# Adaptive-norm block on eight cores: the pattern split one step later, the last gate's product moved, larger filler products

### Which function is being tuned?

```python
x = L0_attn_x                                   # (4, 1024, 256)
mod = (_silu(L0_c) @ L0_wmod).reshape(4, 6, 1, -1)
sa, ca, ga, sb, cb, gb = (mod[:, i] for i in range(6))
ga = (2 * (ga >= 0) - 1) * jnp.maximum(jnp.abs(ga), 0.25)     # gb likewise
h = _layernorm(x) * (1 + ca) + sa
x = x + ga * attention(h)       # silu(hWq), silu(hWk), rope, (q k^T * tril) v, gate, layernorm, Wo
h = _layernorm(x) * (1 + cb) + sb
x = x + gb * ffn(h)

def ffn(x):
    a = gelu(einsum('bsd,nd->bsn', x, input_patterns)).mean(axis=1)     # 2048 patterns
    a = keep_top(a, 256)
    p = gelu(a @ process_input_weights.T)                               # 1024
    v, idx = top_k(p, 128)
    agg = einsum('bk,bkd->bd', softmax(v), process_values[idx])         # 128
    o = gelu(agg @ output_input_weights.T)                              # 2048
    v, idx = top_k(o, 256)
    return broadcast(einsum('bk,bkm->bm', v, output_patterns[idx]))     # one row of 256 a sequence
```

### Which lines change?

- The pattern split has 8 pieces in steps 5 to 12 in place of 9 in steps 4 to 12. ScalarE issues its share of a piece at the end of the step before.
- The last gate is no longer spread at step 11 into `ps_s[0]` and copied by VectorE. The product stands behind the last product of the process stage, in place of one filler product, goes to the upper half of `ps_v`, and ScalarE copies it behind the gelu of the process stage. Two waits on `gb_ready` are added and one is taken out.
- The counting rounds have a filler of 256 columns more. Ahead of the last count of the first round of all, which waits for the last gelu sums, four filler products of 512 columns are added.

```diff
-PAT_STEPS = range(4, 13)
+PAT_STEPS = range(5, 13)
+FILL_SUMS = 4
@@ ScalarE, after the gelu of the process stage
                            ACT.Gelu).then_inc(vals_ready, 1)
+            act.wait_ge(gates_ps, 2)
+            act.activation(gb_rows[:], ps_v[:, E:2 * E], ACT.Copy).then_inc(gb_ready, 1)
             act.wait_ge(shifted_ready, 1)
@@ TensorE
-            def spread_last_gate():
-                pe.wait_ge(blocks_ready[0], NT)
-                mm(ps_s[0][:, 0:E], spread[96:96 + B, :], gate_rows[96:96 + B, :]).then_inc(gates_ps, 1)
...
-                if step == FFN_LAG + 1:
-                    spread_last_gate()
...
+            def fill_round():
+                keep_busy(FILL_ROUND)
+                mm(ps_t[:, 0:E], ones_b[:], filler[:, 0:E])
+
             def select(r):
...
                     for piece in range(len(PIECES) - 1):
+                        if n == 0 and piece:
+                            keep_busy(FILL_SUMS)
                         pe.wait_ge(reached_ready, (len(PIECES) - 1) * n + piece + 1)
...
                         pe.wait_ge(diag_ready, 1)
+                        pe.wait_ge(gb_ready, 1)
                         mm(ps_v[:, 0:B], ones_f[0:B, :], pmax_diag[:]).then_inc(pmax_all_ps, 1)
-                    keep_busy(FILL_ROUND)
+                    fill_round()
...
             last.then_inc(proc_ps, 1)
-            keep_busy(1)
+            mm(ps_v[:, E:2 * E], spread[96:96 + B, :], gate_rows[96:96 + B, :]).then_inc(gates_ps, 1)
             pe.wait_ge(part_ready, 1)
@@ VectorE
-                if step == FFN_LAG + 1:
-                    dve.wait_ge(gates_ps, 2)
-                    dve.tensor_copy(gb_rows[:], ps_s[0][:, 0:E]).then_inc(gb_ready, 1)
...
-            dve.wait_ge(gb_ready, 1)
             dve.wait_ge(tail_set, 16 * TAIL_CONSTS)
...
             select(2, oa, oa[:])
+            dve.wait_ge(gb_ready, 1)
```

### What did one profiled run look like?

One profiled execution on the slowest core, in us unless ns is written; L12 is line 12 of the kernel. 1 busy time (PEld: TensorE's weight loads), 2 busy tenths in 40 slices (PEclk: granted clock), 3 DMA queues, 4 the chain that ended last, 5 costly groups with the idle time before them and its releaser, 6 DMA issues.

```text
span 184.7 us, 4530 instructions; the slowest of 8 cores (180.4 to 184.7 us)
## 1 busy us (share of the span) xinstructions
PE 163.2 (88%) x1702; PEld 117.5 (64%) x1711; DVE 111.7 (61%) x398; ACT 85.7 (46%) x240; POOL 42.6 (23%) x77
## 2 busy tenths in 40 slices
PE   6867694999999999999999999999777988878791
PEld 2324484798978989887788888888534434334360
DVE  4248994599898989985251419001177848737733
ACT  3056616477979779795626555545400023110000
POOL 5041302191744738344115410000000000000000
PEclk9999998799999999999999999999999999999879
DMA  6997993003113030330000000000999306980003
GB/s 137 254 247 257 239 266 119 0 5 114 42 75 117 7 114 9 110 113 4 0 0 4 0 2 0 0 0 4 279 284 328 135 4 173 329 296 2 4 4 114
DMA packets 10853, 19.33 MB, mean 105 GB/s; under 512 B 1184, under 2 KB 7888, under 8 KB 10448
## 3 DMA queue, kind: packets, MB, share of 16 engines
q1 hardware_dynamic: 10480, 18.80, 33.5%
q10 hardware_dynamic: 352, 0.25, 0.6%
HBM read 18.52 MB, written 0.52 MB: 103 GB/s over the span
## 4 chain that ended last, share of the span: by engine, by line
PE 70%; DMA 13%; DVE 8%; issue 3%; SPq 2%; ACT 1%; DVEq 0%; ACTq 0%
PE ps_f L797 33%; PE ps_s L797 9%; PE ps_o L797 9%; DMA wmod_sb<-wmod 7%; DMA pat_raw<-pat_t 7%; PE ps_qk L797 6%; DVE reached L1581 4%; PE ps_v L797 4%; PE ps_t L890 3%; PE ps_t L797 2%; PE ps_f L890 2%; DVE flags L1609 2%; PE ps_v L1056 1%; PE ps_qk L890 1%; SPq L505 1%
## 5 line engine op out<-in xcount | busy, mean ns | idle before, releaser
L655 ACT ACTIVATE ps_f<-ps_f 128x512 f32<-128x512 f32 x31 | 18.1, 583 | 21.5 <-PE ps_f L797 21.5
L797 PE MATMUL ps_f<-h_hi,pat_hi 128*128 128x512 f32 x62 | 24.6, 397 | 0.0
L797 PE MATMUL ps_f<-h_hi,pat_lo 128*128 128x512 f32 x62 | 24.2, 391 | 0.0
L797 PE MATMUL ps_f<-h_lo,pat_hi 128*128 128x512 f32 x62 | 24.2, 390 | 0.0
L797 PEld LDWEIGHTS ps_f<-reached,ones_b 128*128 128x128 bf16 x304 | 9.6, 96 | 16.0 <-DVE reached L1581 16.0
L797 PE MATMUL ps_t<-filler,ones_b 128*128 128x512 bf16 x50 | 16.5, 400 | 1.4 <-ACT oa L789 0.5
L797 PE MATMUL ps_f<-reached,ones_b 128*128 128x15 bf16 x304 | 11.6, 171 | 5.0 <-DVE reached L1581 4.8
L559 POOL TENSOR_TENSOR rstd<-var_eps,nhalf 128x1 f32<-128x1 f32 x16 | 8.8, 552 | 28.0 <-DVE var_eps L1236 28.0
L797 PEld LDWEIGHTS ps_f<-h_hi,pat_lo 128*128 128x128 f32 x62 | 11.6, 188 | 2.6
L797 PEld LDWEIGHTS ps_f<-h_hi,pat_hi 128*128 128x128 f32 x62 | 11.6, 188 | 2.4
L797 PEld LDWEIGHTS ps_f<-h_lo,pat_hi 128*128 128x128 f32 x62 | 11.6, 188 | 2.2
(11 more groups left out here) (245 smaller groups left out, 379.1 us busy)
## 6 DMA issues: line engine op xcount, KB each, us to landing
wp_own<-wp_t SPq DMA_DIRECT2D x7, 512.0 KB, 3.4
wp_over<-wp_t SPq DMA_DIRECT2D x1, 2560.0 KB, 12.2
pat_raw<-pat_t SPq DMA_DIRECT2D x1, 2048.0 KB, 12.1
wp_over<-wp_t SPq DMA_DIRECT2D x1, 2048.0 KB, 19.0
outpat_sb<-outpat SPq DMA_DIRECT2D x1, 2048.0 KB, 16.1
wmod_sb<-wmod SPq DMA_DIRECT2D x1, 1024.0 KB, 12.8
wout_sb<-wout_t SPq DMA_DIRECT2D x1, 1024.0 KB, 9.5
wmod_sb<-wmod SPq DMA_DIRECT2D x1, 512.0 KB, 5.9
```

Of the source, the lines that this page charges most:

```text
L655: act.activation(group_bank(n)[:, :], group_bank(n)[:, :], ACT.Gelu, accum_out=acc[:, b, j, half:half + 1]).then_inc(gelu_done, 1)
L797: return pe.matmul(out_ap, lhsT, rhs, start=start, stop=stop, skip_group_check=True)
```

### How long did it take before?

| | us |
|---|---|
| median of the timed runs | 184.54 |
| fastest run | 184.12 |
| the profiled execution, its time | 186.46 |
| its span on the slowest core (core 0) | 184.7 |
| spans of cores 0 to 7 | 184.7, 181.2, 181.0, 181.7, 182.6, 180.4, 184.1, 181.1 |
| granted TensorE clock of cores 0 to 7, mean | 0.981, 0.970, 0.972, 0.981, 0.979, 0.961, 0.959, 0.973 |
| core 0: TensorE busy | 163.2 (88%) |
| core 0: VectorE busy | 111.7 (61%) |
| core 0: ScalarE busy | 85.7 (46%) |
| core 0: GpSimd busy | 42.6 (23%) |

### What did the forecast say?

The prediction took the kernel as bound by the pattern load where the change acts first, then by saturated TensorE. Core 0 would end 4.2 us earlier, but core 6 limits the gain: 184.5 - 3.3 = 181.2 us, range 179.7 to 183.0.

### Did it help?

The kernel now needs 1.4% less time.

| | before | after |
|---|---|---|
| median of the runs, us | 184.63 | 182.8 |
| ratio, with its 95% interval | | 0.986 (0.982 to 0.991) |
| the profiled execution, its time, us | 186.46 | 182.8 |
| its span on the slowest core, us | 184.7 | 181.0 |
| spans of cores 0 to 7, us | 184.7, 181.2, 181.0, 181.7, 182.6, 180.4, 184.1, 181.1 | 179.2, 179.4, 178.2, 181.0, 179.5, 179.3, 179.0, 179.5 |

The kernel is 1.4% faster: 1.8 us by the medians. Executions in which one die fell behind the other at a lower clock, or that took over 1.5% more than the fastest of the same kernel, are left out of every ratio and mean in this text. The two profiled executions lie 3.66 us apart, twice as much, and that of before took 1.9 us more than a median run of the same kernel.

A forecast was written before the change was run, and what follows sets the result against it.

The forecast's parts named there:

- the forecast of 3.3 us: Whole kernel: the slowest core improves by about 3.3 us, since core 6 gains only 2.6 us and ends at 181.5.
- The gate's product: Saturated pipeline, 36 to 132 us: moving the last gate's product gives about 0.6 us; its new place hides in a wait.
- The pattern load: First split piece, core 0: a step later removes 2.33 us of TensorE idle and about 1.3 us of lowered clock; 3.6 us.
- The step that was wrong: Final subtraction for the slowest core: the 3.3 us gain is taken from 184.5 us, giving 181.2 us.
- core 6 set the time at 181.5 us: Slowest core after the change: core 6, at 184.1 us, lost 1.98 us to the load wait, gains 2.6 us.
- A lowered clock among the first tiles: Fold behind the load wait: with no idle the clock should stay up instead of 0.62, about 1.3 us more gained.
- The fillers: Counting rounds and before the last sums: larger fillers fit into waits at full clock, cost no time and gain nothing.
- the forecast's way to a slower time: Fillers overrun VectorE in 24 lowered-clock rounds, 0.2 us each, early gain lost elsewhere: 188.5 us; slower by over 2%, 0.04.

### Why the gain was 1.8 us, and where the forecast of 3.3 us failed

The kernel went from 184.63 to 182.8 us, ratio 0.986. The measured gain has no single cause. Three parts make it up, and the largest and best shown is that of the larger fillers, which hold the clock of TensorE at its full 2.4 GHz in the selections. Taking the fillers out of the changed kernel cost 0.76 us (183.17 against 182.41 us, standard error 0.24) and 0.65 us on the average core. The gate's product, moved, took 0.64 us out of every core's pipeline. The pattern step alone made the kernel 1.27 us faster, but put on top of the other two it gave 0.57 us with a standard error of 0.38. These three figures sum to 2.0 us; all executions together give 184.27 - 182.41 = 1.86 us. The parts are not independent, though: each made alone, the split gained 1.27 us, the fillers 1.21 and the gate's product 0.44, which is 2.9 us. The forecast of 181.2 us, in a range of 179.7 to 183.0, had the direction, and the measured 182.8 us lies near the upper end of the range. That was in part luck: its sum was put together from other terms than the measured one, and without the fillers, to which it gave nothing, the kernel took 183.17 us, outside the range.

**The pattern load: the mechanism was right, the size was not.** The forecast said that ScalarE's wait for the load holds back the activations that free TensorE, 2.33 us of idle time on core 0 and then 1.3 us at a lowered clock, and that both go. In the two traces this happened: between two VectorE instructions ahead of and behind the wait (`gate_step` and the copy of `yb_rows`) core 0 took 14.0 us before and 10.0 after, where the forecast had 3.6 us for it, core 6 took 12.0 and 10.0, and on core 0 the clock behind the wait rose from 0.62 to 1.00. The step that was wrong is the next one: the loss seen in one execution was subtracted from the median time of all. The profiled execution of before took 186.46 us, the median run 184.5. (By the forecast's own spans the step is 184.7 - 181.5 = 3.2 us, not 3.3.) In three profiles of kernels that still split at step 4 (the fillers alone, the gate's product alone, all but the pattern step) ScalarE waited 2.6 us at most in place of 4.5, and TensorE 0.5 us at most in place of 2.33. Between the two profiled executions the forecast's 3.3 us would have been near: 186.46 - 182.8 = 3.66 us.

**Most of ScalarE's wait was never worth anything.** Over the profiles a wait of 4.5 us idled TensorE for 2.3, one of 3.4 for 1.3, one of 2.6 for 0.5, one of 2.4 for 0.3, and those of 2.2 or less for nothing: about 2.1 us are covered by the attention products that TensorE still has. The cost is thus a tail: it hits the cores on which the load lands late. That is where the step shows: the slowest core lay 1.19 ± 0.09 us above the median core in 26 executions with the split moved, and 1.61 ± 0.10 us in 55 without.

**The slowest core changed.** The forecast let core 6 set the time at 181.5 us. After, it was core 3, at 181.0: its start-up ended at 22.6 us against 20.5 to 21.7 on the others, its clock was 0.66 from 18 to 23 us, and in the profile before it had lost nothing to the load. The forecast was right that the gain is cut by a core that does not share it, but looked for it among those of one execution. It also read core 6's 184.1 us as a loss to the load alone: from `yb_rows` to the last sums that core took 98.7 us where a core at full clock took 97.4, and its clock was 0.83 and 0.84 in two stretches of it (the lines are in the last section).

**A lowered clock among the first tiles is still there.** The forecast expected the clock to stay up once the idle time before the fold was gone. On core 0 of the profile after it did. But in another profile of the same changed kernel the clock of core 0 was 0.66 from 20 to 25 us, after TensorE had stood idle 1.9 us for the first `qk_rot`, and the stretch from `gate_step` to `yb_rows` took 11.3 us where the other cores took 9.8 to 10.5. With the fillers alone taken back, core 5 of one execution stood at half clock, 1.2 GHz, for ten microseconds, with TensorE busy all the time and no wait for the pattern load. That stretch took 15.9 us, and the execution 188.68. The first line is of the former core, the other two of the latter:

```profile
20.00:25.00 5.00, 4.88 (x31) 3.66 (x33) 4.22 (x16) 2.69 (x7) 1.39 (x2) 0.66 0.98 363
...
25.00:30.00 5.00, 5.00 (x31) 3.49 (x31) 2.92 (x5) 0.65 (x2) 0.00 (x0) 0.50 0.54 192
30.00:35.00 5.00, 5.00 (x47) 4.69 (x47) 2.04 (x7) 2.23 (x8) 1.11 (x3) 0.50 0.01 2
```

**The gate's product: right.** The forecast gave 0.6 us. `yb_rows` to the last sums fell from 97.4 us or more to 96.8 or 96.9 on every core of four profiled executions with the product moved. In its new place it stands in the wait for `part`: the transposes of `part` started 0.49 us after ScalarE's copy began, against 0.44 us on cores at full clock before. By the slowest core alone this part could not be seen: moved alone it measured 0.997 (0.992 to 1.002). The average core gained 0.76 us, with a standard error of 0.17.

**The fillers: wrong.** The forecast gave them nothing, since a round is as long with them as without. That premise held at full clock: the rounds of the first and the last selection are 1.25 us apart in both, those of the second 1.02, and only TensorE's idle time ahead of the counts shrank. Waits of TensorE in the selections (total us, times, longest), core 1 before and then core 0 after:

```profile
PE ps_f L797 <- DVE reached L1581: 3.4, 13, 0.4
...
PE ps_f L800 <- DVE reached L1576: 1.5, 5, 0.3
```

What it missed is that the kernel before did not run its selections at full clock. Two stretches of core 5 before, then the like of core 0 with only the fillers changed (the clock is the third number from the end):

```profile
125.00:146.00 21.00, 18.24 (x277) 10.12 (x279) 13.12 (x55) 2.46 (x8) 0.00 (x0) 0.95 0.63 221
...
168.00:175.00 7.00, 6.90 (x138) 3.75 (x138) 4.11 (x23) 0.00 (x0) 0.00 (x0) 0.76 0.02 5
...
125.00:146.00 21.00, 19.53 (x289) 11.03 (x294) 13.12 (x55) 2.30 (x8) 0.00 (x0) 1.00 0.66 226
...
168.00:175.00 7.00, 6.54 (x144) 4.10 (x145) 4.11 (x23) 0.00 (x0) 0.00 (x0) 1.00 0.01 2
```

From 125 to 177 us the clock was 0.82 to 0.98 on all 24 cores of the three kernels with the smaller fillers (before, the split alone moved, the gate's product alone moved) and 1.00 on all 32 cores of the four profiles with the larger ones. On 22 of the 24 it stood at half clock, 1.2 GHz, for 2.6 to 10.2 us of that time. The mean clocks of the cores before, 0.959 to 0.981, hinted at it, and the forecast priced them at zero. In the counting rounds themselves a lowered clock costs little: the two fillers of a round took 1.02 us in place of 0.59 on core 0 before, and the next counts came 1.25 us after the last ones all the same. So the forecast's way to a slower time, 0.2 us more in each of 24 rounds, did not come about. (Those 4.8 us would have led to 189.3 us from 184.5, or 188.7 with the gate's 0.6 us, not to 188.5.) A lowered clock costs where TensorE is the limit. The last stage on core 0 before, where the clock was at half, 1.2 GHz, from about 174.4 us to 177.8:

```profile
174.36 1.02 PE L797 MATMUL ps_t<-filler,ones_b 128*128 128x512 bf16 x2
...
177.24 0.17 DVE L1637 SCALAR_TENSOR_TENSOR masked<-ps_f,w_from 128x16 f32<-128x16 f32 x1 [0.47 <-PE ps_f L797]
177.36 0.59 PE L797 MATMUL ps_t<-filler,ones_b 128*128 128x512 bf16 x1 [0.23 <-issue]
...
177.88 1.05 PE L797 MATMUL ps_o<-outpat_sb,masked 128*1 128x128 f32 x32
```

`masked` was formed from 177.24 on, and the 32 products that use it started 0.64 us later; on core 1, at full clock, they started 0.26 us later. What stands between are the two fillers behind the rank products. From `masked` to the last `ffn_row` core 0 took 2.6 us and core 1 took 2.3. With the gate's product alone moved, a core that stood at half clock for 6.8 us took 46.7 us for its selections, and the core whose clock stood at 0.67 and then 0.81 took 47.5, where the quickest cores beside them took 46.0. The 0.81 is not shown to be a loss that fillers prevent: the kernel before had that level at 104 us too, where TensorE was busy without a break (last section). With the larger fillers no core of four profiled executions took more than 46.3 us; without them three executions range from 45.9 to 47.5.

The Trainium skill, "TensorE: Matmul & The Clock Gate", Part 1, says that the array's clock is gated by how busy TensorE has been and is not a boost but a released throttle. The runs agree with it: the mean clock of a core was 0.974 with the smaller fillers and 0.993 with the larger ones, and nothing else differed between the kernel before and the one with the fillers alone. Which of the two, the larger round or the four fillers before the last sums, holds the clock was not tried apart.

**The split and the average core.** Moved alone, the split gave the average core 0.72 us; on top of the other two parts it gave nothing (179.42 and 179.41 us, errors 0.10 and 0.06). The traces show two small terms that cancel. From `gate_step` to `yb_rows` the average core took 10.1 to 10.3 us in the three profiles mentioned above and 10.0 to 10.2 in three profiles with it moved, so little was left to gain. And the selections, at full clock in both, took 46.1 us with the fillers and the gate's product changed and 46.3 with the split moved too. The 0.2 us are one idle time of VectorE in the second selection, core 2 of the whole change and then of all but the split:

```profile
153.70 0.47 DVE L1576 SCALAR_TENSOR_TENSOR reached<-resid,delta,levels 128x75 bf16<-128x75 f32 x2 [0.25 <-DVE flags L1604]
...
154.45 0.47 DVE L1576 SCALAR_TENSOR_TENSOR reached<-resid,delta,levels 128x75 bf16<-128x75 f32 x2
```

It stands at the same round on all 24 cores of the three profiles with both the split and the gate's product moved, and on none of the 40 cores of the other five. What causes it is open.

**What stays open.** Kernels that differ in nothing but the fillers differ in their selections by 0.2 us on the average core (46.2 and 46.0 us from the kernel before, 46.5 and 46.3 from the changed one) and by 0.4 us with the gate's product moved and the split left (46.5 and 46.1), of which most is that of the two cores at 0.81, while the times of many executions give 0.65 to 0.9 us a core. Single cores lost up to 1.4 us there (0.8 us where the clock fell to half alone), and whether the executions that were not profiled had more of such cores was not seen. Why the three parts give less together than one by one is explained only for the 0.2 us above. The gate's product was not taken out of the changed kernel, so its part there rests on the traces.

### What carries over to other kernels?

On eight cores the time is a maximum over eight, so a wait that one profile shows on its slowest core must be weighed by how often it comes: compare the profiled execution's own time with the median first, and price the wait for a typical execution. When reading an idle time of an engine off the path, subtract what the engine on the path still has to do; here 2.1 us of a 4.5 us wait were free. Fillers that fit into a wait are worth a look where the mean granted clock is short of 1.00 (here 0.974) and a stage follows in which TensorE is the limit.

### What did the runs show of the hardware?

The load of the patterns, 2 MB behind the same loads in the same order, took 12.1 us to land on core 0 before and 9.9 us after, and 8.5 to 12.1 us over the cores of the one execution before. There the split of the first piece started between 24.8 and 29.3 us.

With the gate's product alone moved, core 1 stood at a granted clock of 0.81 in each stretch from 146 to 176 us, and 32 products of the output stage took 1.23 us there where full clock takes 1.05. It is neither of the two levels of 1.2 and 2.4 GHz. TensorE had been busy in all 6 us before, at 0.98, and the dense pipeline from 40 to 125 us had run at 1.00 on the same core:

```profile
40.00:125.00 85.00, 84.97 (x763) 71.67 (x763) 49.44 (x143) 57.46 (x169) 29.58 (x53) 1.00 0.11 33
```

The same level came twice in the profile of the kernel before. Cores 6 and 7 stood at 0.83 from 104 to 110 us, in the dense pipeline, and all of cores 4 to 7, one die, at 0.81 to 0.84 from 128 to 133 us, where core 3 of the other die stood at 1.00. Core 6:

```profile
104.00:110.00 6.00, 6.00 (x26) 4.98 (x25) 0.86 (x3) 3.17 (x10) 1.13 (x2) 0.83 0.00 1
128.00:133.00 5.00, 4.58 (x28) 3.54 (x26) 0.00 (x0) 2.52 (x8) 0.00 (x0) 0.84 0.78 233
```

The Trainium skill, "TensorE: Matmul & The Clock Gate", Part 1, describes a limiter that takes a whole die to 13/16 of the clock when three or more of its cores run dense matmuls. The 0.81 agrees with its level, and the stretch from 128 to 133 us with a whole die. Most of this case does not agree: in eight profiles all eight cores ran 85 us of dense products, from 40 to 125 us, at 0.99 or above, and twice the level came on two cores of a die alone. With the gate's product alone moved, cores 2 and 3 stood at 0.97 and 0.99 from 146 to 168 us beside cores 0 and 1 at 0.81.
